# Several stages of a graph network kernel: paired groups in the logits, a merged base stage, six row buffers, written-out node rounds

**Profiler page.** One profiled execution on the slowest core, in us unless ns is written; L12 is line 12 of the kernel. 1 busy time (PEld: TensorE's weight loads), 2 busy tenths in 40 slices (PEclk: granted clock), 3 DMA queues, 4 the chain that ended last, 5 costly groups with the idle time before them and its releaser, 6 DMA issues. The chain is left out here.

```text
span 6642.7 us, 150929 instructions
## 1 busy us (share of the span) xinstructions
PE 5047.8 (76%) x39221; PEld 4303.0 (65%) x39221; DVE 4856.8 (73%) x18003; ACT 2142.9 (32%) x5377; POOL 3571.5 (54%) x3508
## 2 busy tenths in 40 slices
PE   4999899545555557777777529669999999999664
PEld 3777777334444444666666415469999999999553
DVE  6888888465555543777777558769999999999665
ACT  1000000200000001000000019658888888888100
POOL 3777777167777750777777200036666666666100
PEclk8999999766666666999999865589999999999898
DMA  2333333122222220222222123234444444444353
GB/s 76 86 88 88 84 88 88 23 50 63 62 62 63 63 42 14 66 66 66 66 66 66 26 72 92 68 100 129 127 129 128 128 129 128 128 129 128 109 154 96
DMA packets 405008, 571.25 MB, mean 86 GB/s; under 512 B 110481, under 2 KB 246218, under 8 KB 404830
## 3 DMA queue, kind: packets, MB, share of 16 engines
q1 hardware_dynamic: 244766, 287.21, 15.9%
q0 software_dynamic: 143872, 255.90, 15.0%
q10 hardware_dynamic: 16320, 27.59, 1.2%
HBM read 497.49 MB, written 72.78 MB: 86 GB/s over the span
## 5 line engine op out<-in xcount | busy, mean ns | idle before, releaser
L574 POOL DMA_INDIRECT e_rows<-table_dram,e_idx x1632 | 1595.2, 977 | 552.3 <-issue 514.9
L2014 POOL DMA_INDIRECT message_rows_dram<-x_row,x_pidx x816 | 845.8, 1037 | 691.0 <-ACT x_row L2108 491.0
L787 POOL DMA_INDIRECT e_rows<-table_dram,e_idx x816 | 823.0, 1009 | 248.4 <-issue 239.0
L2071 PE MATMUL bank<-x_w,x_hid 128*128 128x128 f32 x6528 | 832.0, 276 | 5.8 <-ACT x_hid L2116 5.8
L830 PE MATMUL bank<-e_rows,e_hot 128*128 128x160 f32 x1632 | 440.5, 440 | 512.7 <-DMA e_rows<-table_dram,e_idx 254.2
L2071 PEld LDWEIGHTS bank<-x_w,x_hid 128*128 128x128 f32 x6528 | 811.5, 192 | 24.9 <-ACT x_hid L2116 6.3
L644 PE MATMUL bank<-e_hot,e_prod_v 128*96 128x96 f32 x4896 | 788.4, 271 | 0.0
L594 ACT ACTIVATE e_hid<-bank 128x256 f32<-128x256 f32 x408 | 156.4, 383 | 1940.9 <-PE bank L617 1936.0
L639 PE MATMUL bank<-e_hot,e_prod_s 128*128 128x128 f32 x3264 | 717.0, 302 | 69.8 <-DVE l_acc_x L707 44.4
L830 PEld LDWEIGHTS bank<-e_rows,e_hot 128*128 128x128 f32 x1632 | 370.5, 289 | 550.4 <-issue 272.6
L686 DVE TENSOR_TENSOR e_prod_s<-bank,e_rows 128x128 f32<-128x128 f32 x1632 | 460.2, 282 | 358.3 <-DMA e_rows<-table_dram,e_idx 357.4
(11 more groups left out here) (397 smaller groups left out, 9823.6 us busy)
## 6 DMA issues: line engine op xcount, KB each, us to landing
x_ea<-in_attr64T SPq DMA_DIRECT2D x408, 128.0 KB
x_scaled<-attn_rows_dram SPq DMA_DIRECT2D x408, 128.0 KB
e_rows<-table_dram,e_idx POOLq DMA_INDIRECT x2448, 2.6
a_row<-message_rows_dram ACTq DMA_DIRECT2D x204, 132.0 KB, 3.0
a_row<-message_rows_dram SPq DMA_DIRECT2D x204, 132.0 KB, 2.6
e_attr<-in_attr64T SPq DMA_DIRECT2D x408, 64.0 KB
g_wide<-low_rows_dram SPq DMA_DIRECT2D x204, 128.0 KB, 2.9
x_attn_wide<-attn_rows_dram SPq DMA_DIRECT2D x408, 64.0 KB
```

What stands on the lines that cost most here:

```text
L574: nc.gpsimd.indirect_dma_start(rows[:, k.h4, j, :], None, t.table, bass.IndirectOffsetOnAxis(ap=idx[:, k.h4, j:j + 1], axis=0)).then_inc(r ...
L787: nc.gpsimd.indirect_dma_start(rows[:, k.h4, j, :], None, t.table, bass.IndirectOffsetOnAxis(ap=idx[:, k.h4, j:j + 1], axis=0)).then_inc(r ...
L2014: nc.gpsimd.indirect_dma_start(a.rows, bass.IndirectOffsetOnAxis(ap=pidx[:, k.h2, j:j + 1], axis=0), row[:, k.h2, j, :], None).then_inc(se ...
L2071: nc.tensor.matmul(o[:, s * O:(s + 1) * O], hid[:, s, c, e], w2[:, s, c, :], start=(j % 2 == 0 and s == 0 and c == 0), stop=False, skip_gr ...
```

**Timings so far.**

| what | value |
|---|---|
| time, median of 3 runs | 6641.29 us (6635.3 to 6641.85) |
| the profiled execution's own time, and its span | 6644.46 us, 6642.7 us |
| busy: TensorE, VectorE, GpSimd, ScalarE | 5047.8, 4856.8, 3571.5, 2142.9 us |
| logits, 4005 to 4295 us: TensorE, VectorE, ScalarE busy of 290 us | 244.67, 234.17, 243.80 us, granted clock 0.50 |
| source base stage, from 4307 to 4326 us | 19 us |
| flow_sums over groups, 6185 to 6577 us: TensorE, VectorE busy of 392 us | 238.38, 235.91 us, granted clock 0.95, DMA share 0.47 |
| product node stage, 2456 to 2590 us: TensorE busy of 134 us | 119.90 us, granted clock 0.68 |
| gated node stages, 1203 to 1263 and 3735 to 3790 us: TensorE busy | 53.73 of 60, 40.32 of 55 us |

**Reference program.**

```python
concat = jnp.concatenate([xn[col], xn[row]], axis=-1)
logits = jax.nn.leaky_relu(concat @ w_att + b_att, SLOPE)
...
attn = _masked_softmax(logits, mask[:, None])   # mask: row < col, or row > col
h = attn * flow_in
h = _block(h, w1, b1, g1, be1)
h = _block(h, w2, b2, g2, be2)
h = jnp.where(mask[:, None], h, 0.0)
return jax.ops.segment_sum(h, row, num_segments=n)
...
flow_total = jnp.concatenate([flow_t2d, flow_d2t], axis=1)
upd = _block(flow_total, node_w, node_b, node_g, node_be)
upd = upd + _block(xn, self_w, self_b, self_g, self_be)
```

**Modification.** Five things. In logits the one-hots of the high part, the products and their reduction cover two groups in one instruction (400 elements a partition in place of 200), done every second step; the picks of two groups share a PSUM bank. source_windows is gone as a stage: its instructions stand inside softmax, between the maximum and the shift. In flow_sums the row buffers, the relative positions and the one-hots have six turns in place of four, a group's rows are loaded in one DMA on SyncE's queue in place of two halves on SyncE's and ScalarE's, and the loop body has 12 groups in place of 4. In the node stages the five rounds are written out, sT and vT have two turns, and half of the next round's mix is issued ahead of a round's transposes (or second product). In the product stage S is 96 partitions high, with zeros in the spare rows.

```diff
+UF, FI, RF = 12, NG // 12, 6
...
+class FlowGroup:
...
+        self.h2, self.h6 = c % 2, c % RF
...
+        self.done, self.prev, self.back2, self.back4, self.back6 = (
+            self.n + k for k in (RF + 1, RF, RF - 1, RF - 3, RF - 5))
...
+                def mix(i, q):
+                    c = slice(i * NB * P + q * half, i * NB * P + q * half + half)
+                    if i:
+                        pe.wait_ge(S["mixed_copied"], (i - 1) * 2 + q + 1)
+                    nc.tensor.matmul(s_ps[q][0:srows, 0:half], weights[:, 0, 0:srows], acc.A[:, 0, c], start=True,
+                                     stop=False)
+                    nc.tensor.matmul(s_ps[q][0:srows, 0:half], weights[0:96, 1, 0:srows], acc.C[:, c],
+                                     start=False, stop=True)
+                    terms = [(weights[:, 2 + k, :], acc.A[:, k, c]) for k in range(3)]
+                    terms.append((weights[0:96, 5, :], acc.B[:, c]))
+                    if not rot:
+                        terms += [(weights[0:96, 6 + k, :], acc.X[:, k, c]) for k in range(3)]
+                    for m, (a, b) in enumerate(terms):
+                        last = nc.tensor.matmul(v_ps[q][0:96, 0:half], a, b, start=m == 0,
+                                                stop=m == len(terms) - 1)
                     last.then_inc(S["mixed"], 1)
+
+                def turn(i):
+                    pe.wait_ge(S["mixed_copied"], i * 2 + 2)
                     pe.wait_ge(S["pre"], i + 1)
                     for u in range(NB):
+                        nc.tensor.transpose(out[u][:, 0:srows], sT[0:srows, i % 2, u * P:(u + 1) * P],
                                             t.ident[0:srows, 0:srows])
+                        last = nc.tensor.transpose(out[u][:, 96:192], vT[:, i % 2, u * P:(u + 1) * P],
+                                                   t.ident[0:96, 0:96])
                     last.then_inc(S["turned"], 1)
+
+                mix(0, 0)
+                mix(0, 1)
+                for i in range(NI):
+                    if i + 1 < NI:
+                        mix(i + 1, 0)
+                    turn(i)
+                    if i + 1 < NI:
+                        mix(i + 1, 1)
 
...
+                def copies(i):
                     for q in range(2):
-                        nc.scalar.copy(sT[0:srows, q * half:(q + 1) * half], s_ps[q][0:srows, 0:half])
-                        last = nc.scalar.copy(vT[:, q * half:(q + 1) * half], v_ps[q][0:96, 0:half])
-                    last.then_inc(S["mixed_copied"], 1)
+                        act.wait_ge(S["mixed"], i * 2 + q + 1)
+                        if i > 1 and q == 0:
+                            act.wait_ge(S["turned"], i - 1)
+                        nc.scalar.copy(sT[0:srows, i % 2, q * half:(q + 1) * half], s_ps[q][0:srows, 0:half])
+                        nc.scalar.copy(vT[:, i % 2, q * half:(q + 1) * half],
+                                       v_ps[q][0:96, 0:half]).then_inc(S["mixed_copied"], 1)
+
...
+            def mix(i, q):
+                c = slice(i * NB * P + q * half, i * NB * P + q * half + half)
+                if i:
+                    pe.wait_ge(S["mixed_copied"], (i - 1) * 2 + q + 1)
+                terms = [(weights[0:96, 5 + k, :], acc.V[:, 1 + k, c]) for k in range(3)]
+                terms.append((weights[0:96, 0, :], acc.S[:, 0, c]))
+                for m, (a, b) in enumerate(terms):
+                    nc.tensor.matmul(s_ps[q][0:96, 0:half], a, b, start=m == 0, stop=m == len(terms) - 1)
+                terms = [(weights[0:96, 1 + k, :], acc.S[:, 1 + k, c]) for k in range(3)]
+                terms.append((weights[0:96, 4, :], acc.V[:, 0, c]))
+                terms += [(weights[0:96, 8 + k, :], acc.V[:, 1 + k, c]) for k in range(3)]
+                for m, (a, b) in enumerate(terms):
+                    last = nc.tensor.matmul(v_ps[q][0:96, 0:half], a, b, start=m == 0, stop=m == len(terms) - 1)
                 last.then_inc(S["mixed"], 1)
+
+            def second(i):
+                pe.wait_ge(S["mixed_copied"], i * 2 + 2)
+                if i:
+                    pe.wait_ge(S["tmp"], i)
                 for u in range(NB):
+                    nc.tensor.matmul(out[u][:, 0:64], sT[:, i % 2, u * P:(u + 1) * P], weights[0:96, 11, 0:64],
                                      start=u % 2 == 0, stop=False, skip_group_check=True)
+                    last = nc.tensor.matmul(out[u][:, 64:D], vT[:, i % 2, u * P:(u + 1) * P], weights[0:96, 12, :],
                                             start=False, stop=True, skip_group_check=True)
                 last.then_inc(S["out"], 1)
 
+            mix(0, 0)
+            mix(0, 1)
+            pe.wait_ge(S["spare_rows"], 1)
+            for i in range(NI):
+                if i + 1 < NI:
+                    mix(i + 1, 0)
+                second(i)
+                if i + 1 < NI:
+                    mix(i + 1, 1)
+
...
             def pick_parts(k):
                 pe.wait_ge(S["hot_src"], k.done)
                 pe.wait_ge(S["hot_dst"], k.done)
-                pe.wait_ge(S["prod"], k.back2)
+                pe.wait_ge(S["prod"], k.back4 if k.h2 else k.back3)
                 for j in range(TG):
                     for s in range(2):
+                        at = (2 * (j + k.h2 * TG) + s) * NT
                         for q in range(3):
-                            last = nc.tensor.matmul(pick[k.h2][:, (2 * j + s) * NT:(2 * j + s + 1) * NT],
+                            last = nc.tensor.matmul(pick[k.h4 // 2][:, at:at + NT],
                                                     hot[:, k.h2, s, j * P:(j + 1) * P], third[:, q, :, s],
                                                     start=q == 0, stop=q == 2)
                 last.then_inc(S["picked"], 1)
...
                                         ALU.is_equal).then_inc(S["hot_src"], 1)
 
             def high_hots(k):
-                dve.wait_ge(S["prod"], k.back2)
+                dve.wait_ge(S["prod"], k.back4)
                 nc.vector.tensor_tensor(
-                    hh[:, k.h2], a.iota[:, 0:NT].unsqueeze(1).broadcast_to([P, 2 * TG, NT]).rearrange(
+                    hh[:, k.h4 // 2], a.iota[:, 0:NT].unsqueeze(1).broadcast_to([P, 4 * TG, NT]).rearrange(
                         "p (j s) c -> p j s c", s=2),
-                    a.high[:, k.span(TG), :].unsqueeze(3).broadcast_to([P, TG, 2, NT]),
-                    ALU.is_equal).then_inc(S["hot_high"], 1)
+                    a.high[:, k.span(TG, -TG, 2 * TG), :].unsqueeze(3).broadcast_to([P, 2 * TG, 2, NT]),
+                    ALU.is_equal).then_inc(S["hot_high"], 2)
 
             def multiply(k):
                 dve.wait_ge(S["hot_high"], k.done)
                 dve.wait_ge(S["picked"], k.done)
-                dve.wait_ge(S["logit"], k.back2)
-                nc.vector.tensor_tensor(prod[:, k.h2], pick[k.h2][:, 0:2 * TG * NT].rearrange(
-                    "p (j s c) -> p j s c", j=TG, s=2), hh[:, k.h2], ALU.mult).then_inc(S["prod"], 1)
+                dve.wait_ge(S["logit"], k.back4)
+                nc.vector.tensor_tensor(prod[:, k.h4 // 2], pick[k.h4 // 2][:, 0:4 * TG * NT].rearrange(
+                    "p (j s c) -> p j s c", j=2 * TG, s=2), hh[:, k.h4 // 2], ALU.mult).then_inc(S["prod"], 2)
 
             def reduce(k):
                 dve.wait_ge(S["prod"], k.done)
-                nc.vector.tensor_reduce(a.logit[:, k.span(TG)], prod[:, k.h2], AX.XY, ALU.add).then_inc(
-                    S["logit"], 1)
+                nc.vector.tensor_reduce(a.logit[:, k.span(TG, -TG, 2 * TG)], prod[:, k.h4 // 2], AX.XY,
+                                        ALU.add).then_inc(S["logit"], 2)
 
             def step(at):
+                pair = at(-1) if at(-1) and at(-1).h2 else None
+                if pair:
+                    multiply(pair)
                 if at(1):
                     low_hots(at(1))
-                if at(-1):
-                    multiply(at(-1))
-                if at(0):
+                if pair:
+                    reduce(pair)
+                if at(0) and at(0).h2:
                     high_hots(at(0))
-                if at(-1):
-                    reduce(at(-1))
...
-def softmax(core, t, ins, a):
+def softmax(core, t, ins, a, order):
...
+            nc.gpsimd.iota(startI[:], pattern=[[GE, 2]], base=0, channel_multiplier=2 * GE).then_inc(s_iota, 1)
...
-def source_windows(core, t, a, order):
...
-                    sp.wait_ge(S["sums"], k.back4)
-                    sp.dma_start(row[0:64, k.h4, :, :].rearrange("p j c -> p (j c)"),
-                                 rows[k.span(1), 0:64].rearrange("a p f -> (a p) f")).then_inc(in_[k.h4], 16)
+                    sp.wait_ge(S["sums"], k.back6)
+                    sp.dma_start(row[0:P, k.h6, :, :].rearrange("p j c -> p (j c)"),
+                                 rows[k.span(1), 0:P].rearrange("a p f -> (a p) f")).then_inc(in_[k.h6], 16)
 
                 passes(sp, step)
 
```

(160 more changed lines are left out.)

78 lines of the change are left out of this document (26 added, 52 removed).

**Outcome.** New time over old: 0.974, so faster.

The changed kernel takes 6465.67 us (median of 4 runs, 6463.27 to 6469.54), before 6638.6 us (6635.3 to 6641.85): a ratio of 0.974, 95% interval 0.9723 to 0.9757, about 173 us less. The span of the profiled execution fell from 6642.7 to 6465.2 us, 177.5 us.

A forecast was written before the change was run, and what follows sets the result against it. The largest term was the source sums, held by row loads through four buffers. Savings of 120 + 22 + 13 + 8 = 163 us off 6641 gave 6478 us, between 6435 and 6540.

The forecast's parts named there:

- The sums' loop: Source sums: six buffers let the loop of sums, load and relative positions span five groups, not three; 120 us less.
- The pace before: Source sums before the change: groups come 1.91 us apart, 390 us for 204.
- The pace after: Source sums with six buffers: VectorE's 1.20 us plus some waiting gives 1.3 us a group, 265 us in all.
- One load in place of two: Source sums: one 264 KB load replacing two of 132 KB may land later and eat a little of the gain.
- loads served one after another: Source sums, way to slower: one queue serves loads at 2.6 us each; sums 530 us, total about 6738; slower 0.03.
- The node stages: Product, first-layer and last-layer node stages: the early mix removes TensorE's waits for ScalarE's copies; together 22 us less.
- TensorE's waits for ScalarE's copies: Product stage: waits of 9.1 and 7.4 us, taken to occur in each round, which the early mix removes.
- a higher clock: Product stage, at granted clock 0.68: node stages give more than 22 us if it rises; no size given.
- The first gated stage: First layer's node stage: two table loads of 1.28 us and a sigmoid stand between copies, so little comes back.
- the last gated stage: Last layer's node stage: should give some 6 us.
- The base stage: Source base stage, 19 us alone: only VectorE's work, some 4 us, stays on the path; 13 us less.
- The logits: Logits: ScalarE is busy 1.32 of 1.45 us a group, so VectorE's saving mostly becomes idle time; 8 us less.

**Why the total came out near the forecast and three of its terms did not.**

The forecast was 6478 us, 163 us off; measured were 6465.67 us, 173 off. That it came so near is luck: the total hid two errors of opposite sign, of about 43 us in the source sums and 49 us in the node stages, and a third, of 7 us, in the logits.

**The cause of the gain.** The largest single cause is the six row buffers in the source sums. With four put back in the changed kernel this stage took 332.7 us in place of 282.0, and VectorE again waited 98.8 us for row loads, against 0.3. The second is the zeros that make the product stage's S (its edge sums) and the copy of its mixed S 96 rows high: with 64 rows, and the new order of the rounds, the stage took 113.2 us in place of 73.4, at a mean granted clock of 0.71 in place of 0.97. Together 50.7 + 39.8 = 90.5 us of the 173.

**The sums' loop: the mechanism right, the size wrong.** The forecast said that sums, load and relative positions form a loop through the buffers, that six would break it, and that VectorE would then set the pace. All of that was seen. But it counted 120 us, and the stage gave 77.0, of which the buffers gave 50.7; with four buffers the longer loop body gave 8.8 us (359.0 to 350.2) and the single load 17.5 us (350.2 to 332.7), which the forecast had not counted as gains. The pace before was sized wrong: 1.91 us a group came from a stretch of 392 us that began 22 us ahead of the first group and ended 10 us behind the last; from the first to the last group it was 359.0 / 203 = 1.77 us. The pace after was forecast at 1.30 us; that is the median step, but the mean is 1.39, because at each turn of the loop's body of twelve groups a step takes 1.95 us or more and the next three 1.43 to 1.52.

That the median step met the forecast is luck too. TensorE's 1.17 us a group is right as busy time (238.2 us for 204), but 8 x 291 ns, from which the forecast had it, is 2.33 us: the matmuls overlap. And VectorE's three instructions (1.20 us in sum) with a little waiting were the wrong account of the pace, since the instructions overlap in part (the addition starts 0.21 us after the start of a 0.23 us instruction, the one-hots 0.20 us after the start of a 0.29 us one). With a constant in place of the window's register (all sums then go to one place) the stage took 212.1 us, 1.04 us a group, below that sum. What stands between is the register load at the head of each step, and the arithmetic that hangs on it: 69.9 us in 204 groups.

**One load in place of two: a doubt that did not come true.** The forecast feared that the load of 264 KB on one queue would land late. It landed in 2.9 us at the median (two halves before: 2.6 and 3.0 us), and with two half loads put back beside six buffers the stage took 283.0 us, 1.0 us more. The way to a slower kernel that the forecast named, loads served one after another, did not happen: groups came 1.39 us apart, less than half the time that a load took to land, so several were under way at once.

**The node stages: 22 us forecast, 71.1 measured.** The term that was mis-sized is the product stage. The forecast gave it TensorE's waits for ScalarE's copies, 9.1 and 7.4 us, and left a higher clock as a mere possibility; the stage gave 53.4 us. One of the two waits was misread: the 9.1 us are a single wait ahead of the stage's first matmul, not one in each round, and one of 8.7 us stands there after the change as well. With the old order of the rounds put back and the 96 rows kept, the stage lost only 7.9 us, at a mean granted clock of 0.93. So the early mix is worth about 8 us, and the rows, to which the forecast gave nothing, the larger part: 39.8 us. (With 64 rows the new order, the written-out rounds and the second turns of the copies gave 13.6 us together, 126.8 to 113.2.) How the rows act on the clock stays open, and S and its copy were changed together, so which of the two matters is not told apart.

The Trainium skill, "TensorE: Matmul & The Clock Gate", section "Why this matters for your kernels", asks for TensorE to be kept busy, without long idle gaps between bursts of matmuls, so that its throughput does not drop. In this case that was not enough: with 64 rows TensorE was busy 10.00 of 10 us and the granted clock fell to 0.52 and 0.50 all the same; the measurement decides.

The first gated stage was forecast at little, because ScalarE's table loads would stand between its copies; it gave 9.0 us. Before, the trace has ten table loads of 1.28 us between 1195 and 1275 us; after, with the rounds written out, it has one. This is the view of ScalarE's groups after, from 1195 to 1265 us:

```profile
L1042 ACT COPY f_vT<-bank 96x320 f32<-96x320 f32 x10 | 4.2, 423 | 0.0
L1041 ACT COPY f_sT<-bank 96x320 f32<-96x320 f32 x10 | 4.1, 414 | 45.3 <-PE bank L1011 45.3
L1050 ACT ACTIVATE f_sig<-f_pre 128x480 f32<-128x480 f32 x5 | 3.0, 603 | 29.1 <-DVE f_pre L1068 29.1
L1050 ACT ACT_TABLE_LOAD x1 | 1.3, 1283 | 0.0
```

On ScalarE copies and sigmoid still alternate, ten copies of each kind and five sigmoids; only the loads are gone, and ScalarE waits for its partners. How much of the 9.0 us are the loads and how much the early mix no run tells; the last gated stage, without a sigmoid in its rounds, gave 8.7 us where 6 were forecast. The Trainium skill, "ScalarE activation tables: per-element evaluation and per-set limits", section "Table sets in the compiler and the runtime", says that the back end places table loads per block. The trace agrees as far as it goes: five rounds in a loop had loads in each round, the written-out rounds one.

**The base stage: right.** The forecast was that only VectorE's work of the base stage, and none of its waits, would stay on the path: 13 us less; measured 13.2. Its small instructions stand in softmax now, and its two DMA trips and its reduction go on behind VectorE's other work.

**The logits: hardly a gain.** The forecast was that a part of VectorE's saving would show, 8 us; measured 1.0, and even that lies at the start: from the first to the last of ScalarE's one-hots it is 293.4 us before and after. Halving the number of VectorE's instructions there shortened its work, but ScalarE's two instructions of 687 and 629 ns and the gap behind each fill the 1.45 us of a group before and after. TensorE's wait for VectorE's products even grew, from 12.3 to 17.3 us in stretches of about 180 groups, since a product now comes for two groups at once; that did not make the stage longer.

**What to carry to other kernels.**

Size a loop through buffers from the first to the last of its own instructions, not from a window of the stage, and before forecasting the pace behind it, look at what the sequencer does at the head of a step and at the turn of the loop: once the wait for data is gone, a register load there can set the pace. When the mean time of the same matmul differs between stages or kernels, look at the granted clock before adding up pauses, and try the height of the operands as well as the order. Rounds written out can take out more than the loop: here also ScalarE's table loads.

**What the runs showed of the hardware that was not expected.**

The granted clock of TensorE fell to 0.50, that is 1.2 of 2.4 GHz, in a stage where TensorE was busy 112.87 of 115 us, when a part of its matmuls had operands of 64 rows; with 96 rows, 32 of them zeros, and the same number of matmuls, it stayed at 1.00 from 10 us into the stage to its end, and the same 80 matmuls of layer 1's vector part took 432 ns each in place of 593. Dropping a register load and the addresses made from it took 69.9 us off 204 groups, 0.34 us each, though the idle time of VectorE ahead of the relative positions fell by only 42.5 us; the rest is closer overlap (in the steps looked at, the addition starts 0.13 us behind the relative positions in place of 0.21).
